# One field of tiles 4, 8 and 12 fetched by SyncE row by row through DRAM, in place of three of GpSimd's gathers

**Profiler page.** How to read it: one execution, slowest core, us unless ns; L and a number is a source line. 1 busy time by engine, 2 the same in 40 slices (tenths; PEclk the granted TensorE clock), 3 DMA queues, 4 the chain that set the end, 5 groups by cost and what they waited for, 6 DMA issues and landing times. The chain is left out here.

```text
span 946.2 us, 12060 instructions
## 1 busy us (share of the span) xinstructions
PE 797.2 (84%) x3584; PEld 639.3 (68%) x3584; DVE 583.1 (62%) x1732; ACT 513.1 (54%) x978; POOL 467.4 (49%) x452
## 2 busy tenths in 40 slices
PE   5366977979797978879797969797889999999996
PEld 1235765867576767667676757675768778888884
DVE  6136864848474655647474748465567855666668
ACT  4156764737382746546373738374657754444441
POOL 6754555565554646464546465464620024444442
PEclk9677978989797979797888889797979999999999
DMA  8920010101101010101010110101003621111100
GB/s 325 355 79 14 20 43 22 41 23 41 44 18 40 22 37 25 38 24 37 21 39 22 39 44 19 40 23 37 25 33 136 213 96 46 45 44 44 44 0 1
DMA packets 28133, 53.50 MB, mean 57 GB/s; under 512 B 10931, under 2 KB 11287, under 8 KB 28106
## 3 DMA queue, kind: packets, MB, share of 16 engines
q1 hardware_dynamic: 12288, 31.36, 9.7%
q0 software_dynamic: 13344, 13.21, 5.3%
q10 hardware_dynamic: 2474, 8.61, 2.3%
HBM read 45.17 MB, written 11.63 MB: 60 GB/s over the span
## 5 line engine op out<-in xcount | busy, mean ns | idle before, releaser
L543 POOL DMA_INDIRECT xb<-table_scratch,idx_all x396 | 378.0, 955 | 287.7 <-issue 121.0
L582 PE MATMUL acc<-w_hi,x_hl 128*128 128x512 f32 x416 | 185.1, 445 | 31.3 <-DVE x_hl L1164 26.4
L583 PE MATMUL acc<-w_lo,x_hl 128*128 128x512 f32 x416 | 176.9, 425 | 3.5 <-issue 3.3
L584 PE MATMUL acc<-w_hi,x_hl 128*128 128x512 f32 x416 | 177.0, 425 | 2.3 <-issue 2.2
L582 PEld LDWEIGHTS acc<-w_hi,x_hl 128*128 128x128 f32 x416 | 86.6, 208 | 51.2 <-issue 36.3
L876 ACT ACTIVATE st<-st 128x1 f32<-128x1 f32 x32 | 6.5, 203 | 206.6 <-DVE st L1276 206.6
L566 POOL TENSOR_TENSOR raw_lo<-raw_lo,raw_hi 128x1024 f32<-128x1024 f32 x14 | 33.5, 2393 | 165.3 <-ACT raw_lo L1046 165.3
L1270 DVE BATCH_NORM_STATS2 small<-acc 128x6 f32<-128x512 f32 x32 | 20.7, 690 | 144.0 <-remote 144.0
L584 PEld LDWEIGHTS acc<-w_hi,x_hl 128*128 128x128 f32 x416 | 86.3, 207 | 24.5 <-issue 4.2
L582 PE MATMUL acc<-w_hi 128*128 128x512 f32 x256 | 101.2, 395 | 1.3 <-DVE w_lo L1428 1.3
L583 PEld LDWEIGHTS acc<-w_lo,x_hl 128*128 128x128 f32 x416 | 86.9, 209 | 21.3 <-issue 6.6
(11 more groups left out here) (125 smaller groups left out, 1379.0 us busy)
## 6 DMA issues: line engine op xcount, KB each, us to landing
raw_lo<-in_L_rec_W SPq DMA_DIRECT2D x26, 512.0 KB, 4.8
h_scratch<-h_row ACTq DMA_DIRECT2D x16, 512.0 KB
raw_hi<-h_scratch SPq DMA_DIRECT2D x16, 512.0 KB, 3.2
xb<-table_scratch,idx_all POOLq DMA_INDIRECT x396
raw_hi<-in_L_rec_W SPq DMA_DIRECT2D x6, 512.0 KB
table_scratch<-in_L_rec_emb_table SPq DMA_DIRECT2D x4, 768.0 KB
raw_hi<-in_L_rec_b SPq DMA_DIRECT2D x1, 512.0 KB, 4.0
raw_hi<-in_L_rec_ln_g SPq DMA_DIRECT2D x1, 512.0 KB, 6.6
```

What stands on the lines that cost most here:

```text
L543: done = nc.gpsimd.indirect_dma_start(out=to, out_offset=None, in_=table, in_offset=at_row)
L582: nc.tensor.matmul(o, a, w, start=first, stop=False)
L583: nc.tensor.matmul(o, a, v, start=False, stop=False)
L584: return nc.tensor.matmul(o, b, w, start=False, stop=last)
```

**Timings so far.**

| what | value |
|---|---|
| median of 3 runs | 951.55 us (947.01 to 954.6) |
| profiled execution, its own time | 948.08 us |
| its span | 946.2 us |
| PE busy | 797.2 us (84%) |
| DVE busy | 583.1 us (62%) |
| ACT busy | 513.1 us (54%) |
| POOL busy | 467.4 us (49%) |
| POOL's gathers from the table's copy (L543) | 396, 378.0 us busy, mean 955 ns |
| granted TensorE clock, mean | 0.893 of full speed |

**Computes.**

```python
cont_emb = emb_table[:13][None, :, :] * conts[:, :, None]
cate_emb = emb_table[cates]                       # 2048 x 26 rows of 64 floats
cc = jnp.concatenate([cont_emb, cate_emb], axis=1)
gram = jnp.einsum('bfd,bgd->bfg', cc, cc)
pairs = gram[:, ROWS, COLS]                       # upper triangle, 39 x 39
X = jnp.concatenate([cont_emb.reshape(2048, -1), cate_emb.reshape(2048, -1), pairs], axis=1)
X = jax.nn.relu(_layernorm(X @ W1 + b1, ln1_g, ln1_b))    # 1024 wide
X = jax.nn.relu(_layernorm(X @ W2 + b2, ln2_g, ln2_b))    # 1024 wide
logit = jax.nn.sigmoid(X @ Wout + bout)
```

**Patch.** The last field (25) of tiles 4, 8 and 12 is no longer gathered by GpSimd. SyncE writes these three columns of indices to DRAM; then, for each of the three tiles, it loads 128 indices from DRAM into registers, eight at a time, issues one DMA of one table row (256 B) to a staging area in DRAM for each, waits for all 128, waits until TensorE has transposed the tile before, and loads the 128 rows into `xb` with one DMA. SyncE begins this once its weight loads are issued and the table's copy is whole. The loads of `g1`, `be1` and `bout`, which waited for `acc_ready`, now come behind it. TensorE's third group waits for one gather fewer and for `staged_in`. The loops of GpSimd and TensorE go over four tiles a turn in place of two, with more tiles outside the loop on TensorE.

```diff
+STAGED = tuple(range(4, TILES, 4))
+AT_ONCE = 8
...
-            sp.wait_ge(acc_ready, 2)
+            def staged_field(n, x):
+
+                for p in range(0, P, AT_ONCE):
+                    picked = [sp.value_load(staged_idx[at(n), p + q:p + q + 1], min_val=0, max_val=VOCAB + P - 1)
+                              for q in range(AT_ONCE)]
+                    for q, row in enumerate(picked):
+                        sp.dma_start(staged[at(n), p + q, :], table[bass.ds(row, 1), :]).then_inc(rows_staged, 16)
+                sp.wait_ge(rows_staged, 16 * P * (n + 1))
+                sp.wait_ge(trans_ready, NG * x)
+                sp.dma_start(xb[:, (CATE - 1) * DIM:CATE * DIM].unsqueeze(1),
+                             staged[at(n), :, :].rearrange("n p d -> p n d")).then_inc(staged_in, 16)
+
+            sp.wait_ge(idx_step, 5)
...
+            for n in range(COPIES):
+                sp.wait_ge(table_in[n], 16)
+            sp.wait_ge(last_rows_in, 16)
+            sp.wait_ge(staged_idx_out, 16)
+            with sp.Fori(0, len(STAGED)) as n:
+                staged_field(n, 4 * n + STAGED[0])
+
...
-                    for f in range(2 * a, 2 * b):
+                    for f in range(2 * a, min(2 * b, fields)):
...
-            with pool.Fori(0, (TILES - 2) // 2) as i:
-                for u in range(2):
-                    gather(2 * i + (2 + u), u, tied=True)
+            for x in range(2, STAGED[0]):
+                gather(x, x % 2, tied=True)
+            with pool.Fori(0, len(STAGED)) as i:
+                for u in range(4):
+                    gather(4 * i + (STAGED[0] + u), u % 2, tied=True, fields=CATE - 1 if u == 0 else CATE)
...
-                pe.wait_ge(gathered[g], n * x + n)
+                pe.wait_ge(gathered[g], n * x + n if landed is None else 16 * landed)
+                if staged_here is not None:
+                    pe.wait_ge(staged_in, 16 * staged_here)
```

More of the change, by code:

```diff
@@ L68 @@
 NG = len(GROUPS)
+IN_LAST = 2 * (GROUPS[-1][1] - GROUPS[-1][0])
 SAMPLES = 4
@@ L139, in build @@
     table = nc.dram_tensor("table_scratch", (VOCAB + P, DIM), F32, kind="Internal").ap()
+    staged_idx = nc.dram_tensor("staged_idx", (len(STAGED), P), U32, kind="Internal").ap()
+    staged = nc.dram_tensor("staged_rows", (len(STAGED), P, DIM), F32, kind="Internal").ap()
     h1_dram = nc.dram_tensor("h1_scratch", (P, TILES, HID), F32, kind="Internal").ap()
@@ L265, in build @@
         gathered = [sem(f"gathered{g}") for g in range(NG)]
+        staged_idx_out = sem("staged_idx_out")
+        rows_staged = sem("rows_staged")
+        staged_in = sem("staged_in")
         trans_ready = sem("trans_ready")
@@ L458, in _ @@
                 sp.dma_start(raw_lo[EK + FT][at_row:at_row + n, :], W1[row:row + n, :]).then_inc(w1_in[EK + FT], 16)
-            sp.wait_ge(acc_ready, 2)
+            def staged_field(n, x):
[9 more added lines that the diff above has]
+            sp.wait_ge(idx_step, 5)
+            with nc.allow_non_contiguous_dma(reason="an index to each row"):
+                sp.dma_start(staged_idx.rearrange("n p -> p n"),
+                             idx_all[:, :].rearrange("p (x f) -> p x f", f=CATE)[:, STAGED[0]::4, CATE - 1]
+                             ).then_inc(staged_idx_out, 16)
+            for n in range(COPIES):
[4 more added lines that the diff above has]
+                staged_field(n, 4 * n + STAGED[0])
             with nc.allow_non_contiguous_dma(reason="a parameter to each partition"):
@@ L468, in _ @@
             a, b = GROUPS[NG - 1]
-            sp.wait_ge(gathered[NG - 1], 16 * 2 * (b - a) * TILES)
+            sp.wait_ge(gathered[NG - 1], 16 * (2 * (b - a) * TILES - len(STAGED)))
             load_h1(sp, 0, 0)
@@ L518, in table_whole, with gather @@
                 pool.wait_ge(last_rows_in, 16)
-            def gather(x, par, first=False, tied=False):
+            def gather(x, par, first=False, tied=False, fields=CATE):
                 pool.wait_ge(idx_done, x + 1)
@@ L594, in half_k_tile, with transpose_group @@
                              w1_lo[:, kt, h * HALF:(h + 1) * HALF], kt == 0, kt == KT - 1)
-            def transpose_group(x, g, first=False):
+            def transpose_group(x, g, first=False, landed=None, staged_here=None):
                 a, b = GROUPS[g]
                 n = 16 * 2 * (b - a)
-                pe.wait_ge(gathered[g], n * x + n)
+                pe.wait_ge(gathered[g], n * x + n if landed is None else 16 * landed)
+                if staged_here is not None:
+                    pe.wait_ge(staged_in, 16 * staged_here)
                 if g >= 2:
@@ L679, in _, with share @@
             transpose_group(0, 0, first=True)
-            def share(x, what, first, last):
+            def share(x, what, first, last, landed, staged_here):
                 if what == "own 1":
@@ L687, in share @@
                 elif what == "own 3":
-                    transpose_group(x, 3)
+                    transpose_group(x, 3, landed=landed, staged_here=staged_here)
                 elif what in ("v 3", "v 4", "v 5"):
@@ L714, in k_tile, with iteration @@
                 return done
-            def iteration(x, par, order=STEADY, first=False, last=False):
+            def iteration(x, par, order=STEADY, first=False, last=False, landed=None, staged_here=None):
                 if not isinstance(x, int) or x >= 2:
@@ L724, in iteration @@
                     if isinstance(what, str):
-                        share(x, what, first, last)
+                        share(x, what, first, last, landed, staged_here)
                     elif what < EK:
@@ L793, in _ @@
             iteration(2, 0)
[L794 to L797, removed]
+            iteration(STAGED[0] - 1, 1)
+            with pe.Fori(0, len(STAGED) - 1) as i:
+                for u in range(4):
+                    iteration(4 * i + (STAGED[0] + u), u % 2, landed=(4 * IN_LAST - 1) * i + (IN_LAST * (STAGED[0] + u + 1) - 1),
+                              staged_here=i + 1 if u == 0 else None)
+            for x in range(STAGED[-1], TILES - 1):
+                iteration(x, x % 2, landed=IN_LAST * (x + 1) - len(STAGED),
+                          staged_here=len(STAGED) if x == STAGED[-1] else None)
+            iteration(TILES - 1, 1, LAST, last=True, landed=IN_LAST * TILES - len(STAGED))
             product2(1, 1)
```

**Outcome.** The kernel now needs 79.6% more time.

| what | before | after |
|---|---|---|
| median of 10 runs | 949.2 us (943.54 to 954.6) | 1705.41 us (1695.9 to 1711.24) |
| profiled execution, its own time | 948.08 us | 1704.59 us |
| its span | 946.2 us | 1702.8 us |
| granted TensorE clock, mean | 0.893 | 0.722 |

The ratio of the times is 1.7964 (95% interval 1.7908 to 1.802): the change costs 756 us.

What follows compares the result with a forecast made beforehand. The prediction took the kernel's pace to stay at 44.1 us a tile, with SyncE's row issues (58 us a tile) and index loads hidden within 185 and 176 us, so nothing was added: 951 us, range 944 to 1130 us.

Steps and rivals of the forecast that it cites:

- Removing the three gathers gains nothing: GpSimd's gathers in steady tiles: all that could be won is 3 x 1.25 us of an engine that waits anyway.
- no row shows TensorE waiting for a gather: Steady tiles: GpSimd idles 6.55 us after tile 9's last gather; TensorE transposes that field 21 us after the gather's issue.
- What counts is whether SyncE's rows come in time: SyncE, free from about 48 us: about 185 us for tile 4's 128 rows, about 176 us each for tiles 8 and 12.
- A row issue at 0.45 us: SyncE's small DMA issue, 0.41 to 0.58 us in the rows, taken as 0.45: 58 us a tile.
- About 1 us a row is left for the index and its address: SyncE's index loads: if a batch's eight overlap or are short, 80 to 150 us estimated, and everything hides.
- The strongest way to slower: SyncE's loads each wait alone 1.4 us: 237 us a tile, tile 4 53 us late, end near 1130 us; nearly as likely as hiding.
- The 63 us: Lateness of tiles 8 and 12 each, if every SyncE load waits alone for its round trip.
- Likeliest no change, with 0.43 for slower: Whole kernel: 951 us; chances 0.05 faster by over 1%, 0.52 within 1%, 0.43 slower by over 1%.
- the one unpriced term: SyncE's load of an index into a register, which no row prices; about 200 ns by the skill, 1.4 us if waiting alone.

**Why the prediction was wrong.**

The main cause: SyncE needs 429 us for the 128 rows of one field, TensorE gets through four tiles in 177 us, and so it waits for SyncE three times, 242, 255 and 256 us. These 753 us are nearly the whole loss of 756 us. About 330 of the 429 us are the index loads: with the 384 row transfers replaced by 48 the kernel still took 1397.71 us, and with eight indices to a load instead of one, and every row transfer kept, it took 1165.37 in place of 1705.41 us.

Point by point:

- *Removing the three gathers gains nothing.* This held as far as it was tested: in the changed kernel TensorE's waits for the late rows (752.9 us) make up nearly all of the difference (756 us), and with eight indices to a load as well (207.8 of 210.4 us), so no gain of the removal is to be seen. The reason given, that no row shows TensorE waiting for a gather, was too weak: with eight indices to a load and all of GpSimd's gathers of tiles 2 to 15 left out, four tiles took about 130 us in place of 177 us. Spread over the 104 gathers of four tiles, (177 - 130)/104, that is some 0.5 us a gather, as an estimate, and so little for three.
- *What counts is whether SyncE's rows come in time; it has 185 us for tile 4 and about 176 us for each later field.* This was the right test and about the right budget: SyncE was free at 47 us, though its first index load came only at 57.7 us; TensorE came to tile 4's last transposes at 483.2 - 242.0 = 241 us, and four tiles took about 177 us.
- *A row issue at 0.45 us.* Too low. The transfer itself takes 0.52 us, but with the register work ahead of it rows start 0.78 us apart, so a field's rows are 100 us and not 58. Alone that would still have fitted, by this sum.
- *About 1 us a row is left for the index and its address, and the loads probably fit, since they may overlap or be short.* This step failed. It had no row behind it. Each index is two dependent loads, a pointer (1.01 us) and the word behind it in DRAM (0.62 us); with register work, the check and the gaps between them it is about 2.24 us in all, and the eight of a batch run one after the other (17.9 us). With that term the prediction's own sum comes to 128 x (2.24 + 0.78) = 387 us, twice the budget. While GpSimd rested, waiting for tile 4 like the other engines, a batch of eight rows did take (448.44 - 255.42)/8 = 24.1 us, 386 us a field; beside GpSimd's gathers it took (225.36 - 77.80)/5 = 29.5 us, and that, with the landing and the turn to the next field, makes up the 429 us.
- *The strongest way to slower: one round trip of 1.4 us a load, 237 us a field, 1130 us at the end.* The mechanism was the one that came, each load waiting alone and the lateness repeated in all three fields. Its size was too small: 429 us in place of 237 us a field, because an index costs 2.24 us and not 1.4 (two loads and about 0.6 us around them in place of one round trip), the row issue was short by 0.33 us, and GpSimd's gathers slow SyncE further. (The 63 us by which it made tiles 8 and 12 late should have been 237 - 176 = 61 us, which changes little.)
- *Likeliest no change, with 0.43 for slower.* Taking the one unpriced term at its favourable end was the error: each 0.1 us a row above the budget comes to about 13 us in every one of the three fields.

The Trainium skill (Runtime: NRT & Kernel Launch, Instruction fetch mechanics) puts a register's load from HBM at about 200 ns. The measurement decides otherwise for single loads: 615 ns for one word in DRAM, 272 ns from SBUF; eight words in one load took 1052 ns, (1052 - 615)/7 = 62 ns for each further word. The Trainium skill (Runtime: NRT & Kernel Launch, The launch sequence) has about 1.3 us for one HBM round trip of a few words; the 1.27 us of the pointer ahead of the eight and the 1.05 us of the eight themselves come near that, while a single word takes half.

What stays open: which resource GpSimd's gathers and SyncE's instructions share. Without them SyncE's rows came faster, 1.42 in place of 2.04 us each with eight indices to a load. But leaving them out takes away both GpSimd's issuing and the gathers' traffic, and no run separates the two.

**What to carry to other kernels.**

A transfer whose address comes from an index in DRAM should be priced as a chain: read the pointer, read the word, check it, issue; here that was 2.24 + 0.78 = 3.0 us a row before anything slows it, against the 1.25 us from one gather of 128 rows by GpSimd to the next. If such loads are needed, several words in one load or an index already in SBUF cut the cost most (429 to 251 and 266 us a field). And where a forecast hangs on one price for which no row exists, the unfavourable end should be the central case if missing the deadline costs far more than meeting it gains.

**What the runs showed of the hardware that was not expected.**

GpSimd's gathers slow SyncE's instruction stream. With eight indices to a load, a row cost 2.04 us beside the gathers; with the gathers of tiles 2 to 15 left out as well, it cost 1.42 us. Beside the gathers even register checks took 0.7 us in bursts: 162 of SyncE's 2016 register instructions for the three fields took over 0.4 us, and 11 with the gathers left out, the last of them at 81 us, 3 us after GpSimd's last gather of the first two tiles. In the kernel with the change, one index to a load, this is the smaller share of the cost: a batch of eight rows took 29.5 us beside the gathers (77.80 to 225.36 us) against 24.1 us while GpSimd rested (255.42 to 448.44 us).

TensorE is slower beside the gathers too. The first row holds four tiles of the kernel before, the second four tiles with eight indices to a load and the gathers left out, between the waits for two late fields (the columns are the stretch, its length, the busy time of PE, PEld, DVE, ACT and POOL, the granted clock, the DMA share and GB/s).

```profile
235.00:412.00 177.00, 150.24 (x671) 122.04 (x671) 107.41 (x355) 99.57 (x183) 99.80 (x105) 0.87 0.10 31
```
```profile
253.00:382.00 129.00, 129.00 (x663) 108.00 (x661) 105.70 (x351) 98.46 (x179) 0.00 (x0) 0.99 0.06 17
```

With the gathers TensorE waits 27 of the 177 us and is busy 150.2 us at a granted clock of 0.87; without them it works 129 us without a gap, at 0.99, so almost all the time at the upper of its two levels (2.4 GHz). Some 27 us of the difference are waits, and some 21 us shorter busy time. These are waits of the same tiles, first in the kernel before, then without the gathers.

```profile
DVE small L1270 <- remote: 45.1, 4, 11.3
PE tr L648 <- issue: 18.0, 17, 1.8
```
```profile
DVE small L1313 <- PE acc L619: 5.4, 4, 2.4
```

TensorE's unexplained 18.0 us are not among the waits any more, and VectorE's wait ahead of a tile's first statistics fell from 11.3 to 1.4 us a tile. This is why the kernel without those gathers comes out at 953.24 us with 153.3 us of waits for the late rows in it: no wait for a gather stands in the steady tiles of the kernel before, and yet its tiles are slower with the gathers than without them. How much of that is the gathers' effect on the instruction streams, and why TensorE's clock is lower beside them, was not tested.
